# A post-norm decoder layer on one core: scores in fp32 row groups, values transposed in column groups, one slot table

**Profiler page.** How to read it: one execution, slowest core, us unless ns; L and a number is a source line. 1 busy time by engine, 2 the same in 40 slices (tenths; PEclk the granted TensorE clock), 3 DMA queues, 4 the chain that set the end, 5 groups by cost and what they waited for, 6 DMA issues and landing times.

```text
span 548.9 us, 5940 instructions
## 1 busy us (share of the span) xinstructions
PE 410.2 (75%) x2147; PEld 341.2 (62%) x2147; DVE 183.9 (33%) x523; ACT 124.4 (23%) x318; POOL 109.5 (20%) x275
## 2 busy tenths in 40 slices
PE   0879449400009999999899999999999999785461
PEld 0645235200008888888788888888888788674350
DVE  0351541500102222313235343354335433354534
ACT  0051440710002222232113122222313222222111
POOL 8603303345480001111010100201201200201000
PEclk9999687755555555555555555555555555556555
DMA  6003573254553000000000000000000000000000
GB/s 153 1 19 73 82 88 73 51 86 90 84 90 53 0 1 1 1 1 1 0 1 1 2 11 0 1 1 10 1 0 11 2 0 11 1 10 1 10 0 20
DMA packets 18541, 14.28 MB, mean 26 GB/s; under 512 B 1880, under 2 KB 18448, under 8 KB 18512
## 3 DMA queue, kind: packets, MB, share of 16 engines
q1 hardware_dynamic: 17872, 13.60, 13.4%
q0 software_dynamic: 640, 0.30, 0.4%
HBM read 9.70 MB, written 4.19 MB: 25 GB/s over the span
## 4 chain that ended last, share of the span: by engine, by line
PE 67%; DVE 10%; DMA 8%; POOL 5%; ACT 4%; issue 3%; SPq 3%; DVEq 0%; POOLq 0%; ACTq 0%
PE bank L629 19%; PE bank L641 6%; PE bank L650 5%; PE bank L712 5%; DMA parts_q<-parts 5%; PE bank L598 4%; PE bank L616 4%; PE bank L563 4%; PE bank L617 4%; SPq L194 3%; DMA xt<-in_x_dram 2%; PE bank L680 2%; PE bank L722 1%; PE bank L536 1%; PE bank L647 1%
## 5 line engine op out<-in xcount | busy, mean ns | idle before, releaser
L629 PEld LDWEIGHTS bank<-va,u 128*128 128x128 f32 x512 | 113.9, 327 | 14.8 <-issue 9.3
L629 PE MATMUL bank<-va,u 128*128 128x9 f32 x512 | 119.6, 364 | 2.3 <-DVE abT L847 2.3
L840 DVE TENSOR_REDUCE nm<-bank 128x4 f32<-128x512 f32 x64 | 43.7, 687 | 224.8 <-PE bank L598 224.6
L616 PE MATMUL bank<-QS,KS 48*128 48x128 bf16 x256 | 57.2, 304 | 5.9 <-ACT nmT L443 5.9
L598 PE MATMUL bank<-KS,QS 48*128 48x128 bf16 x256 | 37.3, 306 | 32.1 <-DMA QS<-parts_q 28.4
L617 PE MATMUL bank<-nmT,sel 48*128 48x128 bf16 x256 | 58.5, 311 | 0.0
L449 ACT ACTIVATE u<-bank 128x512 f32<-128x512 f32 x64 | 38.0, 595 | 86.7 <-PE bank L617 86.7
L598 PEld LDWEIGHTS bank<-KS,QS 48*128 48x128 bf16 x256 | 22.8, 132 | 35.2 <-issue 28.9
L616 PEld LDWEIGHTS bank<-QS,KS 48*128 48x128 bf16 x256 | 33.6, 136 | 11.9 <-ACT nmT L443 9.0
L355 POOL CAST nmt<-nm 128x32 bf16<-128x32 f32 x16 | 3.4, 211 | 181.5 <-issue 177.6
L371 POOL TENSOR_TENSOR x2b<-x,rows 128x256 f32<-128x256 f32 x8 | 5.8, 724 | 151.0 <-DVE x L818 108.0
(11 more groups left out here) (216 smaller groups left out, 536.5 us busy)
## 6 DMA issues: line engine op xcount, KB each, us to landing
KS<-parts_k SPq DMA_DIRECT2D x48, 64.0 KB
QS<-parts_q SPq DMA_DIRECT2D x48, 64.0 KB
parts_k<-parts SPq DMA_DIRECT2D x4, 384.0 KB, 2.5
parts_q<-parts SPq DMA_DIRECT2D x4, 384.0 KB, 9.0
xt<-in_x_dram SPq DMA_DIRECT2D x4, 256.0 KB, 6.8
cin<-in_ctx_dram SPq DMA_DIRECT2D x4, 256.0 KB, 6.8
out_dram<-mT SPq DMA_DIRECT2D x8, 128.0 KB, 1.8
cq<-in_L_attn_convq_w_dram SPq DMA_DIRECT2D x1, 192.0 KB, 2.5
```

Source lines behind the costliest of these rows:

```text
L616: mm(o, KS[r, h // 2, tok], QS[r, h // 2, tok], start=True, stop=False)
L629: ins = mm(ps[4][:, o:o + VW], prob[:, t, i, :], va[:, n, h, :], start=True, stop=True)
L840: nc.vector.tensor_reduce(nm[:, n % 2, TILE * t:TILE * (t + 1)], ps[(0, 1, 1, 0)[t]][:].rearrange("p (h s) -> p h s", h=TILE), AX_X, ALU.m ...
```

**Starting point.**

| what | before |
| --- | --- |
| time, median of 3 | 548.87 us (547.44 to 549.25) |
| span of the profiled execution | 548.9 us (its own time, 548.87 us in the list of times) |
| PE, matmuls | 410.2 us, 75% of the span, 2147 instructions |
| PEld, weight loads | 341.2 us, 62% |
| DVE | 183.9 us, 33% |
| ACT | 124.4 us, 23% |
| POOL | 109.5 us, 20% |
| DMA | 18541 packets, 14.28 MB |

**Reference program.**

```python
# 1. self-attention, 16 heads of 8 features
q_in = linear(x, Wq_w, Wq_b)                       # K alike; V is linear only
Q = linear(concat([q_in, conv1d(q_in, convq_w, convq_b, 3 taps)]), qproj_w, qproj_b)
tau   = sigmoid(conv1d(gelu(conv1d(x, tau1_w, 3 taps, groups=D)), tau2_w))      # per head and query
delta = sigmoid(conv1d(gelu(conv1d(x, del1_w, 3 taps, groups=D)), del2_w))      # per head and key
scores = einsum('bhqd,bhkd->bhqk', Q, K) / sqrt(8) * tau[..., None] + delta[:, :, None, :]
x = layernorm(x + linear(softmax(scores) @ V, out_w, out_b))
# 2. gated cell over ctx, 4 heads of 32 features
ig, fg = gates from concat([x, ctx, ctx])
F = cumsum(log_sigmoid(fg)); log_D = F_s - F_t + ig_t (t <= s); m = max_t log_D
C = (x_h @ ctx_h.T) / sqrt(32) * exp(log_D - m)
h = C @ ctx_h / (max(|sum C|, exp(-m)) + eps)
x = layernorm(x + headnorm(h) * (1 + ln_weight))
# 3. linear layer on quantised x (blocks of 32) and quantised weights
x = layernorm(x + xq @ wq.T + bias)
```

**Change tried.** Almost every function is rewritten. In the parts that carry work:

- Queries and keys stay in fp32 and in SBUF. GpSimd makes copies of the keys (and of the queries) masked to one head of four, side by side, 512 columns a batch. One matmul of 32 rows and 512 columns then gives the scores of four heads, and four of them, on four groups of 32 rows, go to four banks. The split in three parts and the DRAM round trip are gone.
- The transposed scores are made in the same way, with one bf16 matmul a group that adds the negated maximum.
- The values product is transposed: values scaled by exp(delta), padded with zeros, are the loaded operand with 32 columns (one column group), and 128 columns of probabilities move. A second set of such matmuls gives the denominators.
- The cell's running minimum goes to DRAM and is spread over all partitions by a DMA; GpSimd adds mask and gate, and ScalarE takes one exponential of 1024 columns a pair.
- Centring of the first and third norms, of the head norm's context and of the output weights is folded into matrices; part of the norm work moves from DVE to ACT and POOL. `tanh` stands for `sigmoid`.
- All engines use one table of 8 slots a batch (`BT` for a batch, `PT` for a pair); a pair's last slot is 62.

```diff
-AT = dict(att=17, attT=18, y1=19, z1=20, r1=21, x1=22, x1T=23, x1Te=24, gates=25, gab=26, l1=27, lf=28,
-          F=29, g=30, gT=31, scan=32, nGT=33, d=34, em=34, c0=35, c1=40, hst=41, hn=42, sq=43, vs=44,
-          rh=44, z2=45, r2=46, quant=47, xdT=48, xdTe=49, ffn=50, z3=50, r3=51, out=52)
+U = 8
+BT = dict(A=0, max=0, split=4, nmT=6, nmTe=6, Bs=12, exps=12, pv=17)
+PT = dict(keys=24, v=4, ez=4, lnd=26, att=27, y1=28, sq1=29, x1=30, x1T=31, x1Te=31, gates=32, gab=33, l1=33, lf=34, F=34,
+          g=35, gT=36, scan=37, nGT=37, d=38, em=38, dm=41, dec=43, qk0=40, c0=44, qk1=45, c1=46, hst=47, nrm=48, hq=48,
+          vs=49, rh=50, t2=51, z2=52, bn2=53, rs2=54, x2=55, qa=56, xd=57, xdT=58, xdTe=58, ffn=59, z3=60, sq3=61,
+          out=62)
...
-                for i in range(TILE):
-                    h = head_of(t, i)
-                    r, tok = slice(64 * (h % 2), 64 * (h % 2) + ROWS), slice(S * n, S * (n + 1))
-                    ins = mm(ps[bank][:, S * i:S * (i + 1)], QS[r, h // 2, tok], KS[r, h // 2, tok], start=True, stop=True)
-                ins.then_inc(a_ready, 1)
+                if (n := of_batch(slot, "A")) is not None:
...
+                    if n >= 2:
+                        pe.wait_ge(exps, G * (n - 1))
+                    elif n == 1:
+                        pe.wait_ge(maxed, G)
+                    for k in range(G):
+                        r = slice(32 * k, 32 * (k + 1))
+                        mm(sc[k][:], qf[r, n, :], km[r, n % (2 * CB)].rearrange("p j s -> p (j s)"), start=True,
+                           stop=True).then_inc(a_ready, 1)
...
-                    mm(o, KS[r, h // 2, tok], QS[r, h // 2, tok], start=True, stop=False)
-                    ins = mm(o, sel[r3, TILE * t + i, :], nmT[r3, n % 2, :], start=False, stop=True)
+                    pe.wait_ge(maxed, min(G * (n + 2), G * B))
+                    pe.wait_ge(nmT_sb, n + 1)
+                    for k in range(G):
+                        r = slice(32 * k, 32 * (k + 1))
+                        mm(sc[k][:], kf[r, n, :], qm[r, n % (2 * CB)].rearrange("p j s -> p (j s)"), start=True, stop=False)
+                    for k in range(G):
+                        r = slice(32 * k, 32 * (k + 1))
+                        mm(sc[k][:], ones[r, :], nmT[r, n % 2, :], start=False, stop=True).then_inc(b_ready, 1)
...
-                    ins = mm(ps[4][:, o:o + VW], prob[:, t, i, :], va[:, n, h, :], start=True, stop=True)
+                    for t, w in enumerate((vz, ez)):
+                        o = 2 * S * (n % 2) + S * t
+                        for j in range(J):
+                            for k in range(G):
+                                ins = mm(pvb[32 * k:32 * (k + 1), o:o + S], w[:, G * (n % 4) + k, 32 * j:32 * (j + 1)],
+                                         prob[:, n % 2, k, S * j:S * (j + 1)], start=(j == 0), stop=(j == J - 1))
...
-                mm(ps[2][:].rearrange("p (h s) -> p h s", h=NH), identb[:], maskb[:].unsqueeze(1).to_broadcast([P, NH, S]),
-                   start=True, stop=True, skip_group_check=True)
-                for h in range(NH):
-                    ins = mm(ps[2][:, S * h:S * (h + 1)], oneh[:, NH * v + h, :], nG[:, p % 2, :], start=False,
-                             stop=True, skip_group_check=True)
+                    sp.dma_start(scr[p:p + 1, :].rearrange("o (h s) -> (o h) s", s=S), nG[:, p % 2, :]).then_inc(nG_out, 16)
+                    sp.wait_ge(nG_out, 16 * (p + 1))
...
+                    sp.dma_start(dec[:, p % 2].rearrange("p h s -> p (h s)"),
+                                 scr[p].partition_broadcast(P)).then_inc(spread[p % 2], 16)
...
+                    link(nc.gpsimd.tensor_tensor(t, t, maskb[:].unsqueeze(1).to_broadcast([P, 2 * NH, S]), ALU.add))
+                    nc.gpsimd.tensor_tensor(t, t, g[:, p % 2, :].unsqueeze(2).to_broadcast([P, 2 * NH, S]), ALU.add).then_inc(dm_done, 1)
```

More of the change, by code:

```diff
@@ L79, in decoder_kernel @@
         t2b = sb("t2b", [H, 1])
-        rows = sb("rows", [P, 4, D])
+        rows = sb("rows", [P, 2, D])
         d2b = sb("d2b", [P, H])
@@ L138, in decoder_kernel @@
         qs8 = sb("qs8", [P, 3, 2 * D // QB]); x8 = sb("x8", [P, 2, D], FP8)
[L139 to L145, removed]
+        xd = abT[:, 0:2, :]; xdT = sb("xdT", [P, 2, S])
+        z3 = abT[:, 2:4, :]; yo = th[:].rearrange("p (i b d) -> p i b d", i=2, b=2)
@@ L176, in decoder_kernel @@
[L176 to L194, removed]
+        k_ps = sem("k_ps"); q_ps = sem("q_ps"); k_sb = sem("k_sb"); qf_sb = sem("qf_sb"); q_sb = sem("q_sb")
@@ L213, in _ @@
[L213 to L232, removed]
+            def col(i, src, s):
+                load(cols[:, i:i + 1], src.rearrange("(c o) -> c o", o=1), s)
+            def load_x(c):
+                load(xt[:, c % 2], x[CB * c:CB * (c + 1)].rearrange("b s d -> s b d"), x_in[c])
@@ new lines, in _ @@
+            load(wf[:], ffn_w, w_v)
+            load_c(0)
+            load_c(1)
+            for c in range(2, NC):
+                sp.wait_ge(xT_ps, c - 1)
+                load_x(c)
+                sp.wait_ge(cT_ps, c - 1)
+                load_c(c)
+            for slot in range(LAST + 1):
+                if (p := of_pair(slot, "scan")) is not None:
+                    sp.wait_ge(nG_done, p + 1)
+                    sp.dma_start(scr[p:p + 1, :].rearrange("o (h s) -> (o h) s", s=S), nG[:, p % 2, :]).then_inc(nG_out, 16)
+                    sp.wait_ge(nG_out, 16 * (p + 1))
+                    if p >= 2:
+                        sp.wait_ge(c_done, 2 * (p - 1))
+                    sp.dma_start(dec[:, p % 2].rearrange("p h s -> p (h s)"),
+                                 scr[p].partition_broadcast(P)).then_inc(spread[p % 2], 16)
+                if (p := of_pair(slot, "out")) is not None:
+                    sp.wait_ge(y_done, p + 1)
+                    sp.dma_start(out[2 * p:2 * p + 2].rearrange("b s d -> s b d"), yo[:, p % 2]).then_inc(stored[p % 2], 16)
@@ L413, in _ @@
+                for j in range(2):
+                    act.wait_ge(conv_done, 4 * c + j + 1)
+                    nc.scalar.activation(u[:, 0, j, :], u[:, 0, j, :], ACT.Gelu).then_inc(gelu_done, 1)
                 act.wait_ge(cT_ps, c + 1)
-                nc.scalar.activation(cT[:, cs, :].rearrange("p b s -> p (b s)"), ps[1][:], ACT.Copy).then_inc(cT_sb, 1)
+                nc.scalar.activation(wide(cT[:, cs, :]), sc[1][:], ACT.Copy).then_inc(cT_sb, 1)
+                act.wait_ge(tau_ps, c + 1)
@@ new lines, in _ @@
+                if (p := of_pair(slot, "sq1")) is not None:
+                    act.wait_ge(y1_ps, p + 1)
+                    if p > 0:
+                        act.wait_ge(x1_done, p)
+                    squares(0, yb[:, 0:2 * D].rearrange("p (b d) -> p b d", b=2))
+                    rstd(0, ss[:, 0, :], 1.0 / D, rs1_done)
+                if (p := of_pair(slot, "x1")) is not None:
+                    if p >= 3:
+                        act.wait_ge(z2_done, p - 2)
+                        act.wait_ge(x1T_ps, p - 2)
+                    act.wait_ge(rs1_done, p + 1)
+                    for v in range(2):
+                        ins = nc.scalar.activation(x1[:, p % 3, v, :], yb[:, D * v:D * (v + 1)], ACT.Copy, scale=rs[:, 0, v:v + 1])
+                    ins.then_inc(x1_done, 1)
@@ L501, in _ @@
+            pe.wait_ge(w_k, 48)
+            pe.wait_ge(w_q, 48)
+            for i, w in enumerate((pk, pq)):
+                for k in range(2):
+                    ins = nc.tensor.transpose(trb[:, P * (2 * i + k):P * (2 * i + k + 1)], w[:, P * k:P * (k + 1)], ident[:])
             ins.then_inc(prep_ps, 1)
-            pe.wait_ge(w_in[1], 16 * W_REST)
+            pe.wait_ge(made, 3)
+            pe.wait_ge(w_t, 16 * 3)
             for j in range(2):
-                mm(ps[0][:, D * j:D * (j + 1)], t2[:, j::2], rep[:].rearrange("h g j -> h (g j)"), start=True, stop=True)
-                mm(ps[0][:, 2 * D + H * j:2 * D + H * (j + 1)], d2[:, j::2], ident[0:H, 0:H], start=True, stop=True)
@@ L545, in _ @@
-            for c in range(NC):
-                pe.wait_ge(x_in[c], 16)
-                if c > 0:
-                    pe.wait_ge(xT_sb, c)
-                for b in range(CB):
-                    ins = nc.tensor.transpose(ps[0][:, S * b:S * (b + 1)], xt[:, CB * c + b, :], ident[:])
+                    ins = mm((yb, qkb)[n][:, D * k:D * (k + 1)], cv[:, k, :], abT[:, 2 * n + 1, :], start=True, stop=True)
+                ins.then_inc(prep_ps, 1)
+            pe.wait_ge(w_s, 16 * 6)
+            pe.wait_ge(w_b, 16 * 2)
@@ new lines, in _ @@
+            for n, w in enumerate((wk, wq)):
+                pe.wait_ge(prep_sb, 4 + n)
+                mm(sc[2 + n][:, 0:TAPS * D], w[:], mT[:, n].rearrange("p k c -> p (k c)"), start=True, stop=True)
+                for k in range(TAPS):
+                    mm(sc[1][:, 4 * n + k:4 * n + k + 1], mT[:, n, k, :], cols[:, 1 - n:2 - n], start=True, stop=True)
```

(152 more changed lines are left out.)

1019 lines of the change are left out of this document (511 added, 508 removed).

**Effect.** Faster: a run takes 27.0% less time than it did.

The changed kernel took 399.13 us (median of 4, 396.82 to 402.17) against 549.04 us beside it: a ratio of 0.7297 (95% interval 0.7244 to 0.7349), 27% less. The profiled execution, with a span of 400.4 us, is the one of 402.17 us.

A forecast was written before the change was run, and what follows sets the result against it. The prediction took TensorE to bound the main loop, at a granted clock of 0.50. About 90 us before the loop, 232 in it and 50 of drain made 372, weighed against 316 at a higher clock to 362 us, range 308 to 425.

The forecast's parts named there:

- The overlap of groups: In the loop, matmuls on four groups overlap: a batch's scores cost 1.75 us, transposed 1.75 plus 0.6, values 3.5.
- Both on one group: Loop if the groups do not overlap: 37 us a batch, kernel about 735 us; chance of slower 0.05.
- Preparation: Ahead of the loop: splits and DMA transport go, so the loop starts near 115 us, or 95; about 90 summed.
- The loop: Main loop over batches: 14.6 us of TensorE work a batch, taken as 14.5 us a batch, 232 us in all.
- the circle of scores, maxima and exponentials: In the loop, banks tie a batch into a cycle of about 9.5 us, filled only partly by other TensorE work.
- The clock: In the loop, denser matmuls may bring back a high clock: a batch about 11 us, the sum 316 us.
- The drain: After the loop: 50 us in place of 59, gaining DMA spread and wide GpSimd adds, losing norm steps.
- the 10 us taken off for a full clock: On the whole sum: weighing 372 us against 316 us at a higher clock gave 362 us.

**Why the prediction was right, and where its steps missed.**

The prediction was 362 us, in a range of 308 to 425; measured were 399.13 us, where the kernel before took 549.04. Faster was right, and the time lies in the range, 37 us above the forecast.

**The overlap of groups: right, and the condition of the gain.** The prediction said that four matmuls on four row groups, or on four column groups, cost about as much time as one, and that otherwise the kernel would be slower than before. With the scores of all groups put on one row group, the changed kernel took 562.09 us, 163 more, and was slower than the kernel before by 2.4% (1.7 to 3.0); the three scores products took 161 us more, a part of it because the loop's clock fell from 0.74 to 0.58. At the same granted clock of 0.50, four scores matmuls took 2.09 us on four groups and 7.19 on one. With the values on one column group it took 450.54 us, 51 more. So without the row groups there is no gain, and the column groups add to it. Both on one group, for which the prediction said about 735 us, was not run.

**The main cause of the measured gain: the loop keeps TensorE busy for 113.5 us less.** Of 148.5 us of span, the loop gives 77.6, the start of the loop 49.0 and the drain 21.9. In the loop TensorE's busy time fell from 298.9 to 185.4 us, and 35.9 us came back as idle time. Two things lie in the 113.5 us. There is less work: at the same clock of 0.50 a batch's values take 3.6 us in place of 7.5, while its scores take 4.6 in place of 5.1, so that the overlap lets fp32 scores cost no more than the scores in bf16 parts did. And the granted clock rose, from 0.50 to 0.68 over the busy stretches: at 0.50 the 185.4 us would be about 250 (an estimate, 185.4 x 0.68 / 0.50), so that some 65 of the 113.5 us are clock and the rest less work. (By difference, the loop's other work grew by some 20 us.) What raised the clock was not isolated, and no run held it down.

**Preparation: right, within a few us.** The prediction worked out 115 us, or 95, for the start of the loop, since the splits in three parts and the way through DRAM go, and put 90 into its sum without a reason for the rest; the first scores came at 86.3 in place of 135.3 us. The kernel before without splits and round trip took 517.95 in place of 549.15 us, so these alone are worth 31 us. What gives the other part of the 49 us was not isolated.

**The loop: mis-sized, with two misses that partly offset.** It was put at 14.5 us a batch, 232 us, on the ground that TensorE's work (14.6 us at half clock) fills the circle of scores, maxima and exponentials. It took 257.4 us, 16.1 a batch, in which TensorE was busy for 11.6 and idle for 4.5. The work was priced too high, as the clock rose, and the idle time was taken as nothing. One cause of that idle time is a term that the prediction put down to the drain alone: GpSimd's two wide adds for the cell's decays, 2.37 and 1.90 us a pair of batches. In the loop they stand, in GpSimd's order, ahead of the product that ends the quantisation, and TensorE waits for that product ahead of the next transposed scores. Without the adds the loop took 228.0 us, with 54.3 idle in place of 72.0, and the kernel 372.9. The longest waits left, over that whole run, were 19.4 us for the first norm and 16.7 for the exponentials that free the banks of the next scores. Letting the product go first gained only 10 us (388.75), as ScalarE and VectorE then waited for the adds ahead of the attention's own work.

**The clock: right that it could rise, wrong in what that gives.** The prediction priced a loop at full clock at 11 us a batch and took 10 us off its sum for it. It leaned on 748 ns for a projection of 512 columns at a mostly high clock, which is the mean of one record; such a matmul leaves two, and the 48 records of the kernel before took 28.2 us, or 1.18 us for each of 24 matmuls. The granted clock did rise, from 0.50 to 0.74 in the loop, but it fell back again and again, often behind an idle gap: behind one of 4.7 us the transposed scores ran at 0.50 and took 2.09 us, where at 1.00 they take 1.14. With useless matmuls put into two such gaps of each pair the clock in the loop was 0.90 and the kernel took 371.93 us, 27 less; a batch then took 14.1 us, not 11, because the waits between engines remain (TensorE was still idle for 54.7 us of that loop, the added matmuls counted as work). The Trainium skill, "TensorE: Matmul & The Clock Gate", section "What's actually happening", puts it that the throttled state is the default and activity releases it; this run agrees, with 0.90 in place of 0.74. The kernel before, at 0.50 with TensorE busy for 298.9 of 335.0 us, shows that a busy engine alone was not enough here, and there the measurement decides.

**The drain: right in kind, 7 us too low.** It was put at 50 us; it took 56.7, where the kernel before took 78.6 from the same mark, the end of the last values product. Leaving out the wide adds took 4.5 us off it.

Of the span of 400.4 us, the sum therefore missed 25 us in the loop and 7 in the drain, less 4 in preparation, and the 10 us taken off for a full clock.

**What to carry to other kernels.**

Where a contraction has 32 rows, or the loaded operand 32 columns, put four independent matmuls on four row groups (here with a bank each) or on four column groups; and put all on one group once to measure the overlap. After such a rewrite TensorE may no longer be the limit (here it was busy for 72% of the loop, 89% before), so price the in-order queues of the other engines: two wide operations, 4.3 us a pair together, on an engine busy for 37% of the span, cost the kernel 26 us, as other engines' work stood behind them. Before putting a shorter busy time down to less work, compare stretches at one clock. Look at the granted clock stretch by stretch, and at what the path does right behind a gap: cheap matmuls in the gap can pay.

**What the runs showed of the hardware.**

- A full engine ran at half clock here. With the scores on one row group TensorE was busy 7.20 of 7.20 us at a granted 0.50; the kernel before held 0.50 through its loop at 89% busy. With the values on one column group the loop had 0.84.
- Work that nothing reads made the kernel faster by 7%: 144 fp32 matmuls added, 27 us gone.
- Four fp32 matmuls of 32 rows and 512 columns on four row groups took 1.14 us at a granted 1.00, where six 128-row matmuls of 512 columns in the projections took 5.42 us at 1.00, 0.90 each. Four in parallel took about a quarter longer than one of these.
